# The experts behind the rounds: the first matrix one chunk further ahead of the second

## The chip, the cores and the metric

The kernel runs on one NeuronCore of a Trainium2 chip. The metric is device time in microseconds (us) of one execution; several executions are taken, and their median counts. The engines that matter here are TensorE (PE in the profile, with its weight loads as PEld), VectorE (DVE), ScalarE (ACT) and SyncE (SP), which issues the transfers. Each has its own instruction stream, works through it in order, and meets the others only at semaphores.

## What is computed

Four blocks run one after the other on 8 sequences of 256 tokens with 288 channels, in fp32. The last of them ends with a mixture of four experts, and this end is what matters here:

```
xf = xn.reshape(-1, C)
cw = ...                                  # top 2 of 4 gates, softmax, zero for the others
hmid = gelu(einsum('tc,ech->eth', xf, w1) + b1[:, None, :])     # C = 288 -> H = 1152
eo   = einsum('eth,ehc->etc', hmid, w2) + b2[:, None, :]        # 1152 -> 288
moe  = einsum('te,etc->tc', cw, eo).reshape(B, N, C)
return x + g_mlp[:, None, :] * moe
```

Every expert is computed for every token, and the weight `cw` (zero for two of the four) is applied to what it gives.

## The kernel before

The kernel is written out by hand: each engine has its own block (`block.tensor`, `block.scalar`, `block.vector`, `block.sync`, `block.gpsimd`), and the order of the calls in it is the order on the engine. fp32 products are made in three passes of a high and a low part (`hi*hi`, `hi*lo`, `lo*hi`), so most operands exist as `_hi` and `_lo`.

Rounds come first (attention of one sequence beside the MLP of another), until about 1564 us. Behind them lies the stage of the change: the list `MIX` (line 396) of 25 items `(e, b)`, expert and sequence. Item 0 is expert 0 on the last sequence, whose first matrix is still done in the last round; then come experts 1 to 3, each on all 8 sequences.

An item has a first matrix, `fc1` (lines 749 to 753), 288 to 1152 features, cut into five chunks k = 0 to 4 of two blocks of 128 features (chunk 4 has one block), seven matmuls of 256 columns (line 443) for a block: 14 in a chunk, 7 in chunk 4. Each chunk fills one PSUM bank. ScalarE's `gelus` (line 1385, activations at line 1390) reads the bank twice and writes `g_hi` and `gf`; VectorE's `split_g` (line 1795, subtraction at line 1800) then writes `g_lo`. The second matrix, `fc2_part` (lines 764 to 773), 1152 to 288 features, takes these chunks by halves j = 0, 1 of the tokens, three matmuls of 288 columns for each block and half (line 771): 12 in a chunk, 6 in chunk 4. It adds up over all five chunks in two banks, `fc2_0` and `fc2_1`, each opened by a small matmul that puts in the bias (line 767). VectorE then scales each bank (line 1976, result `tmp`), which empties it, and adds it to `x` (line 1983).

The eight PSUM banks go round in the order in which TensorE takes them (`Ring.take`, line 69). `fill` (line 432) takes the next bank and waits until what was in it eight takes ago has been read (`drained`). `full` (line 87) waits until a bank is filled, `empty` (line 91) until it is read. An item takes seven banks.

TensorE's loop (lines 928 to 948) goes, for item i: take the banks `fc2_0` and `fc2_1` of i, then for k = 0 to 4: `fc2` of i with chunk k, `fc1` of item i + 1 with chunk k. There is one `g_hi`, `gf` and `g_lo` for all items, so chunk k of i + 1 may be written only when `fc2` of i has read chunk k. TensorE works in order, so a bank `fc1_k` of i + 1 that is full says just that.

VectorE's loop (lines 1960 to 1984) goes, for item i: `split_g` of i + 1 for k = 0 to 3, then the scaling of `fc2_0` and `fc2_1` of i, then `split_g` of i + 1 for k = 4, then the two additions to `x`. ScalarE's loop is at lines 1493 to 1502. SyncE loads the tokens of all sequences for the experts (`m_hi`, `m_lo`, `m_c`; semaphores `m_in[b]`, lines 1091 to 1096) and the weights of the expert after next (lines 1100 to 1107).

Of the kernel before, what the change touches and what calls it, by code (L numbers as in the profile page):

```python
# [22 lines left out]
NB, S, C = 8, 256, 288  # L23
# [63 lines left out]
def full(eng, u):  # L87
    eng.wait_ge(u.filled, u.f)
# [6 lines left out]
def cond_seq(nc, a, out):  # L95
    with ExitStack() as ctx:
# [136 lines left out]
        m_hi = r.sb("m_hi", [P, 2, NB * S], F32R)  # L233
        m_lo = r.sb("m_lo", [P, 2, NB * S], F32R)
        m_c = r.sb("m_c", [3 * CC + 2, NB * S], F32R)

        class Weights:


            def __init__(self, w1_hi, w1_lo, w1_c, w1_raw, w1_c_raw, w2_hi, w2_lo, w2_raw, b2):  # L240
# [12 lines left out]
        sets = [Weights(w1_hi, w1_lo, w1_c, w1_raw, w1_c_raw, w2_hi, w2_lo, w2_raw, b2_r[0]),  # L253
                Weights(x1_hi, x1_lo, x1_c, x1_raw, x1_c_raw, x2_hi, x2_lo, x2_raw, b2_r[1])]
# [55 lines left out]
        def sem(name):  # L310
            return ctx.enter_context(nc.semaphore(name))
# [32 lines left out]
        w_lo = {k: sem(f"{k}_ready") for k in ("qkv", "wp", "w1", "w2")}  # L344
# [19 lines left out]
        m_in = [sem(f"m{b}_in") for b in range(NB)]  # L364
# [31 lines left out]
        MIX = [(0, NB - 1)] + [(e, b) for e in range(1, NE) for b in range(NB)]  # L396

        def mix_key(i):

            return ("mix",) + MIX[i] if i else NU - 1  # L400
# [20 lines left out]
        ring = Ring(ps, filled, drained)  # L421
# [4 lines left out]
        def _(pe):  # L426
# [5 lines left out]
            def fill(u, name, signals=True):  # L432

                d = ring.take(u, name, signals)
                wait(pe, d.drained, d.n - 1)
                return d

            def split_mm(dst, lhs, rhs):

                passes = [(lhs[a_][k], rhs[b_][k]) for k in range(2) for a_, b_ in ((0, 0), (0, 1), (1, 0))]  # L440
                passes.append((lhs[2], rhs[2]))
                for k, (l_, r_) in enumerate(passes):
                    last = mm(dst, lhsT=l_, rhs=r_, start=(k == 0), stop=(k == len(passes) - 1))  # L443
                return last

            def weight(hi, lo, c, a_, b_):
                return ([hi[:, k, a_:b_] for k in range(2)], [lo[:, k, a_:b_] for k in range(2)], c[:, a_:b_])
# [290 lines left out]
            def project(u):  # L738
                pe.wait_ge(o_ready, 2 * (u + 1))
                pe.wait_ge(w_lo["wp"], layer_of(u) + 1)  # L740
                for j in range(TT):
                    d = fill(u, f"proj{j}")
                    passes = [(o, w_, g) for g in range(NG) for o, w_ in ((o_hi, wp_hi), (o_hi, wp_lo), (o_lo, wp_hi))]
                    for k, (o, w_, g) in enumerate(passes):
                        last = mm(d.t[:, 0:C], lhsT=o[:, g, j * P:(j + 1) * P], rhs=w_[:, g, :],  # L745
                                  start=(k == 0), stop=(k == len(passes) - 1))
                    last.then_inc(d.filled, 1)

            def fc1(u, k, ws, hs):
                d = fill(u, f"fc1_{k}")  # L750
                for m in range(2 * k, min(2 * k + 2, HF)):
                    last = split_mm(d.t[:, (m % 2) * S:(m % 2 + 1) * S], weight(*ws, m * P, (m + 1) * P), hs)
                last.then_inc(d.filled, 1)
# [10 lines left out]
            def fc2_part(d, j, ks, g_hi_, g_lo_, hi, lo, b2):  # L764

                if 0 in ks:
                    mm(d.t[:, 0:C], lhsT=ones_4[0:2, :], rhs=b2[:, :], start=True, stop=False)  # L767
                for k in ks:
                    for m in range(2 * k, min(2 * k + 2, HF)):
                        for g_, w_ in ((g_hi_, hi), (g_hi_, lo), (g_lo_, hi)):  # L770
                            last = mm(d.t[:, 0:C], lhsT=g_[:, m, j * P:(j + 1) * P], rhs=w_[:, m, :],  # L771
                                      start=False, stop=(m == HF - 1 and g_ is g_lo_))
                return last
# [57 lines left out]
            for r in range(-1, NU + 1):  # L831
# [93 lines left out]
                if t is not None:  # L925
                    project(t)

            for i, (e, b) in enumerate(MIX):
                ws = sets[e % 2]
                after = MIX[i + 1] if i + 1 < len(MIX) else None  # L930
                pe.wait_ge(w_lo["w2"], 2 * (3 + e))
                ds = [fill(mix_key(i), f"fc2_{j}") for j in range(TT)]
                for k in range(5):
                    pe.wait_ge(g_ready, 5 * (NU - 1 + i) + k + 1)
                    for j in range(TT):
                        ins = fc2_part(ds[j], j, [k], g_hi, g_lo, ws.w2_hi, ws.w2_lo, ws.b2)
                        if k == 4:
                            ins.then_inc(ds[j].filled, 1)
                    if after:
                        e2, b2 = after  # L940
                        nx = sets[e2 % 2]
                        tok = slice(S * b2, S * (b2 + 1))
                        if k == 0:
                            if b2 == 0:
                                pe.wait_ge(w_lo["w1"], 2 * (3 + e2))
                            pe.wait_ge(m_in[b2], 48)
                        fc1(mix_key(i + 1), k, (nx.w1_hi, nx.w1_lo, nx.w1_c),
                            ([m_hi[:, q, tok] for q in range(2)], [m_lo[:, q, tok] for q in range(2)], m_c[:, tok]))


        @block.sync
# [294 lines left out]
        def _(act):  # L1246
# [63 lines left out]
            def high_with_bias(key, k, hi, raw, c_raw, tmp_):  # L1310

                act.wait_ge(raw_in[key], 16 * 5 * (k + 1))
                nc.scalar.activation(hi[:, :, :], raw[:, :, :], ACT.Copy).then_inc(w_hi[key], 1)
                nc.scalar.activation(tmp_[:, 0:c_raw.shape[1]], c_raw[:, :], ACT.Copy).then_inc(w_hi[key], 1)
# [5 lines left out]
            def high_w2(k, hi, raw):  # L1320
                act.wait_ge(raw_in["w2"], 16 * 2 * (k + 1))
                nc.scalar.activation(hi[:, :, :], raw[:, :, :], ACT.Copy).then_inc(w_hi["w2"], 1)
                wait(act, w_lo["w2"], 2 * k)
                nc.scalar.activation(b2_tmp[:, :], b2_raw[:, :], ACT.Copy).then_inc(w_hi["w2"], 1)
# [60 lines left out]
            def gelus(u, k, hi, f_):  # L1385
                d = ring(u, f"fc1_{k}")
                n = min(2, HF - 2 * k)
                full(act, d)
                for dst in (hi, f_):
                    last = nc.scalar.activation(dst[:, 2 * k:2 * k + n, :].rearrange("p m s -> p (m s)"), d.t[:, 0:n * S],  # L1390
                                                ACT.Gelu_apprx_tanh)
                last.then_inc(d.drained, 1)
# [100 lines left out]
            for i, (e, b) in enumerate(MIX):  # L1493
                if i == 0:
                    high_w2(3, x2_hi, x2_raw)
                if b == 2 and 0 < e < NE - 1:
                    to = sets[(e + 1) % 2]
                    high_with_bias("w1", 3 + e, to.w1_hi, to.w1_raw, to.w1_c_raw, x_tmp)
                    high_w2(3 + e, to.w2_hi, to.w2_raw)
                if i + 1 < len(MIX):  # L1500
                    for k in range(5):
                        gelus(mix_key(i + 1), k, g_hi, gf)


# [498 lines left out]
```

## Time and profile before

| | us |
|---|---|
| median of 3 runs | 1976.1 |
| lowest and highest of them | 1973.72, 1976.23 |
| the profiled execution's own time | 1986.86 |
| its span, first to last instruction | 1985.1 |
| mean granted TensorE clock in it | 0.934 of full speed |

The profile is of one execution, 10.8 us longer than the median of the runs. Times in its rows are from the start of its span. The rest of the profiled execution's time, 1.76 us, lies outside of the span. In its rows a bank of PSUM is called `bank`; weights of experts 1 and 3 are `x_hi`, `x_lo`, `x_c`, those of experts 0 and 2 `w_hi`, `w_lo`, `w_c`, and `ones` and `b` are the operands of the bias matmul. The start of a matmul against that of the one before is TensorE's pace; its duration is longer, as matmuls overlap.

### The profile page before, as it was taken

The page shows a single profiled execution, that of the slowest core. Times are in us where ns is not written, and L with a number is a line of the kernel's source. Part 1 is how long each engine was busy: PE and PEld are TensorE (multiplying, and loading weights), DVE is VectorE, ACT ScalarE, POOL GpSimd, SP SyncE. Part 2 cuts the span into 40 slices and gives each one's busy share as a digit, 9 for nine tenths or more (in the row PEclk, how much of TensorE's full clock was granted, in tenths as well). Part 3 has the DMA queues.
Part 4 walks back from the last instruction along what each step waited for, and adds up shares of the span by engine and source line. Part 5 has one row for each costly group of instructions (what it writes and reads, how often), then busy time and mean ns, then how long its engine had stood idle before and what let it go on. Part 6 is the DMA issues. An engine that isn't in the chain of part 4 may idle for free.

```text
span 1985.1 us, 35011 instructions
## 1 busy us (share of the span) xinstructions
PE 1743.6 (88%) x14072; PEld 1469.3 (74%) x14072; DVE 1048.3 (53%) x2213; ACT 867.3 (44%) x1692; POOL 294.6 (15%) x673
## 2 busy tenths in 40 slices
PE   5987888889888888798899999999988899999998
PEld 4646766667666767677777777777776799999998
DVE  2146755667566765466665655665555442242222
ACT  1155444553455444545544555434445342243322
POOL 2032333334443353000000000000000000000000
PEclk8688999998999999899998989989998899999999
DMA  9200000000001100000010200000001600200001
GB/s 242 72 2 9 8 7 7 2 7 8 27 6 47 34 7 2 7 8 7 7 32 14 67 14 20 20 20 20 7 14 53 210 10 10 70 9 8 16 28 30
DMA packets 40877, 58.99 MB, mean 30 GB/s; under 512 B 5000, under 2 KB 34595, under 8 KB 40720
## 3 DMA queue, kind: packets, MB, share of 16 engines
q1 hardware_dynamic: 40720, 56.77, 10.4%
q8 instruction: 115, 1.88, 0.4%
q14 instruction: 42, 0.34, 0.1%
HBM read 48.88 MB, written 7.48 MB: 28 GB/s over the span
## 4 chain that ended last, share of the span: by engine, by line
PE 67%; DVE 12%; ACT 11%; issue 8%; POOL 1%; DMA 1%; SPq 0%; POOLq 0%; DVEq 0%; ACTq 0%
PE bank L443 23%; PE bank L771 17%; PE bank L745 4%; PE bank L647 4%; ACT pT L1376 4%; DVE mx L1751 3%; PE bank L682 3%; PE bank L716 3%; PE bank L462 3%; DVE g_lo L1800 2%; ACT g_hi L1390 2%; PE bank L430 2%; PE bank L767 2%; ACT gf L1390 2%; PE bank L701 1%
## 5 line engine op out<-in xcount | busy, mean ns | idle before, releaser
L1800 DVE TENSOR_TENSOR g_lo<-gf,g_hi 128x512 fp32r<-128x512 f32 (+1 forms) x240 | 155.7, 658 | 360.9 <-ACT gf L1390 360.6
L1390 ACT ACTIVATE g_hi<-bank 128x512 fp32r<-128x512 f32 (+1 forms) x240 | 133.5, 556 | 392.7 <-PE bank L443 391.4
L1751 DVE TENSOR_REDUCE mx<-bank 128x2 f32<-128x512 f32 x384 | 243.6, 679 | 36.4 <-PE bank L682 36.1
L1376 ACT ACTIVATE pT<-bank 128x512 f32<-128x512 f32 x384 | 197.2, 616 | 51.0 <-PE bank L701 50.4
L771 PE MATMUL bank<-w_hi,g_hi 128*128 128x288 f32 x576 | 181.1, 314 | 0.0
L1141 POOL TENSOR_TENSOR rstd<-var_eps,mhalf 128x2 f32<-128x2 f32 x48 | 37.8, 787 | 940.2 <-DVE var_eps L1709 940.2
L771 PE MATMUL bank<-w_lo,g_hi 128*128 128x288 f32 x576 | 174.2, 302 | 0.0
L771 PE MATMUL bank<-w_hi,g_lo 128*128 128x288 f32 x576 | 173.9, 302 | 0.0
L1359 ACT ACTIVATE stack_q<-bank 119x512 fp32r<-119x512 f32 x96 | 57.2, 596 | 259.8 <-PE bank L647 259.7
L682 PE MATMUL bank<-stack_k,stack_q 54*128 54x256 f32 x768 | 102.0, 336 | 55.4 <-ACT stack_q L1359 36.1
L443 PE MATMUL bank<-h_hi,w_hi 128*128 128x256 f32 x432 | 138.1, 320 | 0.0
L1390 ACT ACTIVATE gf<-bank 128x512 f32<-128x512 f32 (+1 forms) x240 | 132.4, 552 | 0.0
L443 PE MATMUL bank<-h_hi,w_lo 128*128 128x256 f32 x432 | 127.6, 295 | 0.0
L682 PEld LDWEIGHTS bank<-stack_k,stack_q 54*128 54x128 f32 x768 | 68.0, 200 | 80.0 <-ACT stack_q L1359 44.7
L443 PE MATMUL bank<-h_lo,w_hi 128*128 128x256 f32 x432 | 127.2, 294 | 0.0
L647 PE MATMUL bank<-qk_hi,place 108*128 108x256 f32 (+1 forms) x384 | 117.2, 330 | 3.2 <-DVE mx L1751 2.1
L716 PE MATMUL bank<-pT,vaug 128*32 128x256 f32 x1536 | 108.7, 404 | 12.7 <-ACT pT L1376 10.8
L771 PEld LDWEIGHTS bank<-w_hi,g_hi 128*128 128x128 f32 x576 | 112.4, 195 | 9.5 <-issue 0.7
L771 PEld LDWEIGHTS bank<-w_lo,g_hi 128*128 128x128 f32 x576 | 112.6, 195 | 0.0
L771 PEld LDWEIGHTS bank<-w_hi,g_lo 128*128 128x128 f32 x576 | 112.5, 195 | 0.0
L647 PE MATMUL bank<-qk_lo,place 108*128 108x256 f32 (+1 forms) x384 | 103.5, 294 | 0.0
L1729 DVE CAST h_hi<-hf_ab 128x512 fp32r<-128x512 f32 x48 | 20.5, 427 | 155.2 <-ACT hf_c L1344 154.5
(318 smaller groups left out, 4746.8 us busy)
## 6 DMA issues: line engine op xcount, KB each, us to landing
gates<-gate_rows SPq DMA_DIRECT2D x72, 144.0 KB, 3.3
w_raw<-in_L_cond_w SPq DMA_DIRECT2D x3, 1296.0 KB
w_raw<-in_L_cond_w SPq DMA_DIRECT2D x3, 1152.0 KB
x_raw<-in_L_cond_w SPq DMA_DIRECT2D x2, 1296.0 KB
x<-in_x SPq DMA_DIRECT2D x1, 2304.0 KB, 17.0
x_raw<-in_L_cond_w SPq DMA_DIRECT2D x2, 1152.0 KB
out_x<-x SPq DMA_DIRECT2D x8, 288.0 KB, 2.5
wrot<-in_L_cond_W SPq DMA_DIRECT2D x1, 2268.0 KB
```

What stands on the lines that cost most here:

```text
L443: last = mm(dst, lhsT=l_, rhs=r_, start=(k == 0), stop=(k == len(passes) - 1))
L462: last = mm(dst, lhsT=w_ if feature else c_, rhs=c_ if feature else w_, start=(k == 0), stop=(k == 2))
L647: last = mm(d.t[:, m * S:(m + 1) * S], lhsT=place[0:rows, j, c, :], rhs=part[0:rows, grp // 2 % 2, grp % 2 * S:(grp % 2 + 1) * S], start=( ...
L682: ins = mm(ds[hd].t[:, j * S:(j + 1) * S], lhsT=stack_q[lo:lo + HR, p, j * P:(j + 1) * P], rhs=stack_k[lo:lo + HR, p, :], start=True, stop ...
L716: last = mm(d.t[32 * k:32 * k + 32, g % 2 * S:(g % 2 + 1) * S], lhsT=vaug[:, j, HG * g + k, :], rhs=pT[:, g % 2, k, j * S:(j + 1) * S], st ...
L745: last = mm(d.t[:, 0:C], lhsT=o[:, g, j * P:(j + 1) * P], rhs=w_[:, g, :], start=(k == 0), stop=(k == len(passes) - 1))
L771: last = mm(d.t[:, 0:C], lhsT=g_[:, m, j * P:(j + 1) * P], rhs=w_[:, m, :], start=False, stop=(m == HF - 1 and g_ is g_lo_))
L1359: nc.scalar.activation(dst, src, ACT.Copy).then_inc(d.drained, 1)
L1376: nc.scalar.activation(pT[:, g % 2, h % HG, :], d.t[:, :], ACT.Exp, scale=SCALE).then_inc(d.drained, 1)
L1390: last = nc.scalar.activation(dst[:, 2 * k:2 * k + n, :].rearrange("p m s -> p (m s)"), d.t[:, 0:n * S], ACT.Gelu_apprx_tanh)
L1751: v.tensor_reduce(mx[:, hd, p, :], d.t[:, :].rearrange("p (j s) -> p j s", j=TT), AX.X, ALU.max, negate=True)\
L1800: v.tensor_tensor(lo, f, f32(hi), ALU.subtract).then_inc(g_ready, 1)
```

## The change

TensorE does chunk 0 of `fc1` of item 1 ahead of the loop, and in the loop `fc2` with chunk k is followed by `fc1` with the chunk after the one that followed before: chunk k + 1 of item i + 1, and behind `fc2` with chunk 4 chunk 0 of item i + 2. So at the border between items i and i + 1 chunk 0 of item i + 2 stands between `fc2` with chunk 4 of item i and the taking of the two banks of item i + 1; at the last border, ahead of item 24, there is no such chunk. The waits on the first matrix's weights and on the tokens (`w_lo["w1"]`, `m_in`) go with chunk 0. A full bank of chunk k no longer says that `fc2` has read the old chunk k, so ScalarE's gelu of chunk k also waits until the next chunk's bank is full, and that of chunk 4 until `fc2_1` of item i is.

```diff
+            def mix_fc1(i, k):
+                e, b = MIX[i]
+                ws = sets[e % 2]
+                tok = slice(S * b, S * (b + 1))
+                if k == 0:
+                    if b == 0:
+                        pe.wait_ge(w_lo["w1"], 2 * (3 + e))
+                    pe.wait_ge(m_in[b], 48)
+                fc1(mix_key(i), k, (ws.w1_hi, ws.w1_lo, ws.w1_c),
+                    ([m_hi[:, q, tok] for q in range(2)], [m_lo[:, q, tok] for q in range(2)], m_c[:, tok]))
+
+            mix_fc1(1, 0)
             for i, (e, b) in enumerate(MIX):
                 ws = sets[e % 2]
-                after = MIX[i + 1] if i + 1 < len(MIX) else None
                 pe.wait_ge(w_lo["w2"], 2 * (3 + e))
                 ds = [fill(mix_key(i), f"fc2_{j}") for j in range(TT)]
                 for k in range(5):
@@ -936,16 +947,9 @@
                         ins = fc2_part(ds[j], j, [k], g_hi, g_lo, ws.w2_hi, ws.w2_lo, ws.b2)
                         if k == 4:
                             ins.then_inc(ds[j].filled, 1)
-                    if after:
...
-                        fc1(mix_key(i + 1), k, (nx.w1_hi, nx.w1_lo, nx.w1_c),
-                            ([m_hi[:, q, tok] for q in range(2)], [m_lo[:, q, tok] for q in range(2)], m_c[:, tok]))
+                    i2, k2 = (i + 1, k + 1) if k < 4 else (i + 2, 0)
+                    if i2 < len(MIX):
+                        mix_fc1(i2, k2)
@@ -1499,6 +1503,7 @@
                 if i + 1 < len(MIX):
                     for k in range(5):
+                        full(act, ring(mix_key(i + 1), f"fc1_{k + 1}") if k < 4 else ring(mix_key(i), "fc2_1"))
                         gelus(mix_key(i + 1), k, g_hi, gf)
```

## Rows read from the trace of the kernel before

**Rows 1.** The page: TensorE's share, its busy tenths and clock in 40 slices, the chain.
```profile
PE 1743.6 (88%) x14072; PEld 1469.3 (74%) x14072; DVE 1048.3 (53%) x2213; ACT 867.3 (44%) x1692; POOL 294.6 (15%) x673
...
PE   5987888889888888798899999999988899999998
...
PEclk8688999998999999899998989989998899999999
...
PE 67%; DVE 12%; ACT 11%; issue 8%; POOL 1%; DMA 1%; SPq 0%; POOLq 0%; DVEq 0%; ACTq 0%
```

**Rows 2.** TensorE's waits from 1560 us to the end: us in total, times, longest.
```profile
PE bank L767 <- DVE tmp L1976: 21.5, 24, 0.9
```

**Rows 3.** Timeline of TensorE over one border: start, duration, what, idle time before.
```profile
1696.58 0.29 PE L443 MATMUL bank<-m_c,x_c 98*128 98x256 f32 x1
1696.70 0.30 PE L771 MATMUL bank<-x_hi,g_hi 128*128 128x288 f32 x1
...
1697.51 0.28 PE L443 MATMUL bank<-m_hi,x_hi 128*128 128x256 f32 x1
...
1698.22 0.28 PE L443 MATMUL bank<-m_c,x_c 98*128 98x256 f32 x1
1699.40 0.37 PE L767 MATMUL bank<-b,ones 2*128 2x288 f32 x1 [0.89 <-DVE tmp L1976]
```

**Rows 4.** Timeline of ScalarE over the same border.
```profile
1696.90 0.60 ACT L1390 ACTIVATE g_hi<-bank 128x512 fp32r<-128x512 f32 x1 [2.17 <-PE bank L443]
1697.39 0.59 ACT L1390 ACTIVATE gf<-bank 128x512 f32<-128x512 f32 x1
1698.55 0.38 ACT L1390 ACTIVATE g_hi<-bank 128x256 fp32r<-128x256 f32 x1 [0.56 <-PE bank L443]
```

**Rows 5.** Timeline of VectorE over the same border.
```profile
1698.02 0.69 DVE L1800 TENSOR_TENSOR g_lo<-gf,g_hi 128x512 fp32r<-128x512 f32 x1 [2.57 <-ACT gf L1390]
1698.63 0.94 DVE L1976 SCALAR_TENSOR_TENSOR tmp<-bank,cw,gates 128x288 f32<-128x288 f32 x2
```

**Rows 6.** Timeline of TensorE: waiting bias matmuls of items 1, 2, 3 and 24.
```profile
1581.36 0.36 PE L767 MATMUL bank<-b,ones 2*128 2x288 f32 x1 [0.89 <-DVE tmp L1976]
...
1599.51 0.36 PE L767 MATMUL bank<-b,ones 2*128 2x288 f32 x1 [0.89 <-DVE tmp L1976]
...
1616.16 0.36 PE L767 MATMUL bank<-b,ones 2*128 2x288 f32 x1 [0.89 <-DVE tmp L1976]
...
1970.92 0.36 PE L767 MATMUL bank<-b,ones 2*128 2x288 f32 x1 [0.89 <-DVE tmp L1976]
```

**Rows 7.** Windows: length, busy us (count) of PE to POOL, clock, DMA share, GB/s.
```profile
1553.00:1564.60 11.60, 11.60 (x71) 11.50 (x71) 4.17 (x14) 4.06 (x9) 0.00 (x0) 0.71 0.90 281
1564.00:1567.00 3.00, 3.00 (x20) 2.41 (x19) 1.14 (x3) 2.97 (x6) 0.00 (x0) 1.00 1.12 323
...
1585.00:1586.00 1.00, 1.00 (x6) 1.00 (x6) 0.00 (x0) 0.00 (x0) 0.00 (x0) 0.50 0.91 294
...
1974.00:1975.00 1.00, 1.00 (x6) 1.00 (x6) 0.00 (x0) 0.00 (x0) 0.00 (x0) 0.50 0.01 1
1602.00:1612.00 10.00, 10.00 (x82) 10.00 (x81) 1.87 (x3) 3.26 (x6) 0.00 (x0) 1.00 0.06 15
```

**Rows 8.** Timeline of TensorE where the rounds end and item 0 begins.
```profile
1564.48 0.28 PE L443 MATMUL bank<-h_c,w_c 98*128 98x256 f32 x1
1564.69 0.39 PE L767 MATMUL bank<-b,ones 2*128 2x288 f32 x1
...
1567.23 0.28 PE L443 MATMUL bank<-m_hi,x_hi 128*128 128x256 f32 x1
```

**Rows 9.** Timeline of SyncE's queue: first store, second-matrix weights, sequence 0's last load.
```profile
1553.77 0.35 SPq L1052 DMA_DIRECT2D m_hi_rows<-h_hi  x1
...
1555.13 0.39 SPq L982 DMA_DIRECT2D x_raw<-in_L_cond_w  x1
...
1557.68 0.73 SPq L1096 DMA_DIRECT2D m_c<-m_c_rows  x1
```

More of the change, by code:

```diff
@@ L938, in _ @@
                             ins.then_inc(ds[j].filled, 1)
-                    if after:
[L940 to L946, printed above, removed]
-                        fc1(mix_key(i + 1), k, (nx.w1_hi, nx.w1_lo, nx.w1_c),
-                            ([m_hi[:, q, tok] for q in range(2)], [m_lo[:, q, tok] for q in range(2)], m_c[:, tok]))
+                    i2, k2 = (i + 1, k + 1) if k < 4 else (i + 2, 0)
+                    if i2 < len(MIX):
+                        mix_fc1(i2, k2)
         @block.sync
```

## Prediction

> **What bounds the kernel now.** I read the page first: TensorE is busy for 88% of the span, the slices of the last fifth read 9 but for one 8 and the end, and the chain that ended last runs through TensorE for 67% [rows 1]. So a change in this stage is worth what it takes off TensorE's own line. Next TensorE's waits over the stage of the experts: there is a single one, the bias matmul of line 767 that waits for VectorE's `tmp`, 24 times, 21.5 us in all, never longer than 0.9 [rows 2]. Twenty-four is the number of borders between the 25 items. The ring says which bank it is: `fc2_1` of item i takes the bank in which `fc2_0` of item i - 1 was, and that one is empty only when VectorE has scaled it.
>
> The timelines of one border show what is late. The last matmul of chunk 3 of `fc1` starts at 1696.58 [rows 3]; ScalarE's gelu starts 0.32 us behind that and its second pass at 1697.39 ends at 1697.98 [rows 4]; VectorE's subtraction starts at 1698.02 and the scaling, which stands behind it in VectorE's order, at 1698.63 [rows 5]; the bias matmul comes at 1699.40 [rows 3]. So the bank is free **2.82 us after the start of chunk 3's last matmul** (1699.40 - 1696.58), although `fc2_0` itself was done long before. In these 2.82 us TensorE has only six matmuls of `fc2` (1696.70 to 1697.51) and the seven of chunk 4, whose last starts at 1698.22 [rows 3]. Without a wait a bias matmul follows 0.21 us behind the last matmul of `fc1`, as at the start of item 0 (1564.48 to 1564.69) [rows 8]. So the border loses 1699.40 - 1698.22 - 0.21 = **0.97 us**.
>
> The third thing is the clock. Five times the granted clock falls to 0.50, which is the level of 1.2 GHz; the windows at 1585 and 1974 us are in the first and the last of these [rows 7]. Each lies behind a waiting bias matmul (these two behind those at 1581.36 and 1970.92 [rows 6]), in a time in which TensorE is busy again without a pause. An item from border to border takes 16.65 us (1599.51 to 1616.16), and one with a fall 18.15 (1581.36 to 1599.51) [rows 6]: **a fall costs 1.50 us**. Four lie in items 1 to 23, the fifth behind the last border, in item 24.
>
> **The change part by part.** No matmul, activation or transfer is added or removed; only the order on TensorE moves, and 120 waits are added on ScalarE.
>
> *The border.* Now chunk 4 stands ahead of the last six matmuls of `fc2`, and chunk 0 of the item after next behind them. The gelu of chunk 3 waits for chunk 4's bank, so its 2.82 us count from chunk 4's last matmul. Behind this matmul TensorE has the six of `fc2` (the next `fc1` matmul 0.93 us on, 1697.51 - 1696.58) and the 14 of chunk 0. Seven matmuls take six steps from 1697.51 to 1698.22, 0.118 each [rows 3], so the last of 14 starts at 0.93 + 13 x 0.118 = 2.47 and the bias matmul is due at 2.47 + 0.21 = 2.68. The bank is free at 2.82. What is left of the stall is 0.14 instead of 0.97: **0.83 us saved at a border**, seven matmuls' worth, and not all of it, since the added wait moves VectorE's work by half a chunk as well. There are 23 such borders: 19.1 us.
>
> *The last border.* Ahead of item 24 there is no chunk 0 to put in, while chunk 4 has moved ahead of the gelu's start: the bias matmul is due at 0.93 + 0.21 less one step, some 1.0, and stalls 1.8. That is 0.83 more than now. **Net of waits: 22 x 0.83 = 18.3 us.**
>
> *The clock.* Where the bias matmul comes without a wait the only pair of this stage, at 1564 to 1567, has the clock at 1.00; ten us of matmuls without a border, 1602 to 1612, have it too [rows 7]. Falls follow waits, and the waits at 23 borders nearly go. I take the four falls of items 1 to 23 as gone, **6.0 us** (bounds: none gone, 0, and the fifth too, 7.5), and leave the fifth, as its border stalls longer.
>
> The Trainium skill, "TensorE: Matmul & The Clock Gate", section "A second HAM failure mode: psum-queue depth-cycling", reports that short idle times between groups of matmuls that cycle through PSUM banks make the clock swing between its two levels. By it falls can stay, as the border still has three short gaps around the bias matmuls; that result is the first rival below.
>
> *The waits on ScalarE.* At each chunk it waits on two banks in place of one, and behind it stand only its own later gelus, and VectorE's subtraction, scaling and, through that, TensorE's bias matmul. For k = 0 to 2 the wait ends where the old one did: the old one came after `fc2` with chunk k and `fc1` with chunk k, the new one after `fc2` with chunk k and `fc1` with chunk k + 1. For k = 4 it ends with `fc2_1`, while the gelu of chunk 3 still runs, so this gelu follows directly; its subtraction stands behind the two scalings and is used an item later. The price of one more wait that is met already is not in a row of ScalarE. TensorE's bias matmul of item 0 has four waits that are met, and its 0.21 us is what the gap is worth without [rows 8]: nothing. At the other end stands a whole release across engines: from the end of the first scaling (two take 0.94 from 1698.63 on, so about 1699.1) to the bias matmul at 1699.40, 0.3 [rows 3, 5], of which a wait is a part. So 0 to 0.3 at each of 23 borders, 0 to 7 us; it can't gain, as it only adds. I take 0, as the nearer row, a met wait, says.
>
> The Trainium skill, "Advanced Engine Details and Errata", section "Network/Comms", gives 50 to 100 ns for a sequencer's read of a semaphore's value. As an estimate from that figure the 23 waits would cost 1.2 to 2.3 us, and the time would be some 1953 to 1954.
>
> *Chunk 0 of item 1, ahead of item 0.* It moves from 1567.23 to about 1564.60 [rows 8], and needs the tokens of sequence 0. If these land just at 1567.23, this costs 2.63 us; if before 1564.60, nothing. Ahead of their end SyncE's queue holds three stores (the tiles' sizes make 610 KB), the second matrix's weights (1298 KB) and these loads (610 KB), the first issued at 1553.77 and the last at 1557.68 [rows 9], 2.58 million bytes in all. By 1564.60 the queue has moved 11.6 us x 281 GB/s = 3.26 million [rows 7]. If it works in order they are there, and I take 0.
>
> *The rest.* The first weights of the next expert are asked for one chunk earlier, but are made four items (67 us) ahead, and the transfers that wait for `fc1_4` and `fc2_1` keep their place. Chunk 0 takes the bank of chunk 4 of the item before, which the short gelu at 1698.55 emptied an item earlier [rows 4]. Nothing.
>
> **Sum.** 18.3 + 6.0 = 24.3 us. The profiled execution's span would go from 1985.1 to 1960.8 and its own time from 1986.86 to 1962.6. The runs' median lies 10.8 below that execution's; I take the same 24.3 off it: 1976.1 - 24.3 = **1951.8 us**.
>
> **The rivals.**
>
> *The falls of the clock stay.* Only the waits are saved: 1976.1 - 18.3 = 1957.8. For it: only five of 24 equal waits have a fall behind them, so the wait alone doesn't decide. Against it: none lies elsewhere in the stage.
>
> *The wait only moves.* If the gelu's new wait delayed VectorE by a whole chunk of `fc1` (14 matmuls, 1.65 us) in place of half a one, the cover of chunk 0 would be eaten up and the time would stay 1976. Against it: behind `fc2` with chunk 3 comes chunk 4, with seven matmuls only.
>
> *Slower: the clock falls at every border.* With fuller work TensorE may be held at 0.50 more often, behind the bias matmuls of items 1 to 24. Each fall more costs 1.50; from 5 + 18.3 / 1.5 = 17 falls on the change loses, and with all 24 the time is 1976.1 - 18.3 + 19 x 1.5 = 1986.3. Against it: the 10 us at 1602 without a pause have 1.00 [rows 7].
>
> **How the numbers follow.** The forecast has 0.70, the falls that stay 0.22, the wait that only moves 0.04, the slower case 0.04. Downwards, with a stall that vanishes wholly (23 x 0.14 = 3.2 us more) and the fifth fall gone, the time is 1947.1; upwards the full price of the waits gives 1951.8 + 7 = 1958.8, the late tokens 2.6, and the falls that stay 1957.8, which don't all come together. With the spread of the runs (2.5 us) the range is 1946 to 1961. What can be told from no change is about 0.2%, 4 us. Faster 0.92, within it 0.04, slower 0.04.
>
> **What would show it.** Right: items of 15.8 us from border to border; the wait of line 767 for `tmp` with some 3 to 5 us in all, the last one about 1.8; the gelu of chunk 3 0.3 us behind the last matmul of chunk 4; the clock at 1.00 through items 1 to 23. Wrong: items of 15.8 with falls between them (first rival); a wait for `tmp` that is still near 0.9 at each border (second); more than five stretches at 0.50 (third); a wait at about 1564 for `m_hi` or `m_c` (the tokens); a gelu that starts 0.4 us or more behind its matmul (the price of the added wait).

## The result, and the profile after

The changed kernel takes **1947.6 us** (median of 4 runs, 1946.95 to 1952.82); the kernel before, run beside it on the same chip, 1976.2 (4 runs, 1973.72 to 1985.72). The ratio is 0.9853, with a 95% interval from 0.9819 to 0.9887. The forecast was 1951.8 and its range 1946 to 1961: the direction and the main mechanism came as forecast, and the time lies 4.2 us below its sum.

The profiled execution of after has an own time of 1947.75 us and a span of 1945.9. Its page (TensorE's share, the clock in 40 slices, the chain by engine), which answers to [rows 1]:

```profile
PE 1724.3 (89%) x14072; PEld 1453.4 (75%) x14072; DVE 1048.8 (54%) x2213; ACT 866.2 (45%) x1692; POOL 295.0 (15%) x673
...
PEclk8688999998998898899999999999989899999999
...
PE 69%; DVE 11%; ACT 9%; issue 7%; POOL 2%; DMA 1%; SPq 0%; POOLq 0%; DVEq 0%; ACTq 0%
```

TensorE's timeline at five places, which answers to [rows 3, 6, 8] (the gelu is now line 1394, the subtraction 1805, the scaling 1981):

```profile
1554.00 0.29 PE L443 MATMUL bank<-h_c,w_c 98*128 98x256 f32 x1
1554.12 0.29 PE L443 MATMUL bank<-m_hi,x_hi 128*128 128x256 f32 x1
...
1555.68 0.28 PE L443 MATMUL bank<-m_c,x_c 98*128 98x256 f32 x1
1555.89 0.40 PE L767 MATMUL bank<-b,ones 2*128 2x288 f32 x1
...
1571.73 0.36 PE L767 MATMUL bank<-b,ones 2*128 2x288 f32 x1
...
1587.55 0.36 PE L767 MATMUL bank<-b,ones 2*128 2x288 f32 x1
...
1663.82 0.28 PE L443 MATMUL bank<-m_c,x_c 98*128 98x256 f32 x1
1663.94 0.30 PE L771 MATMUL bank<-x_hi,g_hi 128*128 128x288 f32 x1
...
1664.74 0.28 PE L443 MATMUL bank<-m_hi,x_hi 128*128 128x256 f32 x1
...
1666.30 0.28 PE L443 MATMUL bank<-m_c,x_c 98*128 98x256 f32 x1
1666.64 0.37 PE L767 MATMUL bank<-b,ones 2*128 2x288 f32 x1
...
1714.07 0.37 PE L767 MATMUL bank<-b,ones 2*128 2x288 f32 x1
...
1729.81 0.37 PE L767 MATMUL bank<-b,ones 2*128 2x288 f32 x1
...
1933.04 0.29 PE L771 MATMUL bank<-x_hi,g_lo 128*128 128x288 f32 x1
1933.26 0.39 PE L767 MATMUL bank<-b,ones 2*128 2x288 f32 x1
```

What is to be seen: no bias matmul carries a wait any more, and TensorE's waits over this stage have no row at all where [rows 2] had 21.5 us. At the border at 1666 the bias matmul comes 0.34 us behind the last matmul of chunk 0 (1666.30 to 1666.64), 0.13 more than the 0.21 of a gap without a wait (1555.68 to 1555.89). The 3.0 us that 23 such borders still lose stand in these gaps; the profile counts none of them as a wait. Items take 15.82 us in expert 1 (1571.73 to 1587.55), where they took 16.65.

ScalarE and VectorE at that border, and VectorE at the last one, which answer to [rows 4, 5]:

```profile
1664.14 0.60 ACT L1394 ACTIVATE g_hi<-bank 128x512 fp32r<-128x512 f32 x1 [1.34 <-PE bank L443]
1664.63 0.59 ACT L1394 ACTIVATE gf<-bank 128x512 f32<-128x512 f32 x1
1665.11 0.39 ACT L1394 ACTIVATE g_hi<-bank 128x256 fp32r<-128x256 f32 x1
```

```profile
1665.26 0.69 DVE L1805 TENSOR_TENSOR g_lo<-gf,g_hi 128x512 fp32r<-128x512 f32 x1 [1.74 <-ACT gf L1394]
1665.87 0.94 DVE L1981 SCALAR_TENSOR_TENSOR tmp<-bank,cw,gates 128x288 f32<-128x288 f32 x2
...
1934.30 0.94 DVE L1981 SCALAR_TENSOR_TENSOR tmp<-bank,cw,gates 128x288 f32<-128x288 f32 x2
```

The chain is the one of before: gelu, subtraction, scaling, bias matmul. Only what TensorE does meanwhile has changed: six matmuls of `fc2` and fourteen of `fc1`, in place of six and seven.

The window over the stage (length, busy us and count of each engine, mean clock, DMA share, GB/s), which answers to [rows 7]:

```profile
1554.00:1941.00 387.00, 385.56 (x2913) 369.80 (x2911) 131.19 (x232) 135.27 (x257) 0.00 (x0) 1.00 0.14 40
```

The mean clock is 1.00 here, up to the last matmuls: no fall is left.

**Where the time went.** From the last `fc1` matmul of the rounds to the span's end the stage took 1985.1 - 1564.48 = 420.6 us before [rows 8] and takes 1945.9 - 1554.00 = 391.9 now: 28.7 us less, and the medians differ by 28.6. So all of it lies in this stage. The two profiled executions also reach the stage 10.5 us apart. That belongs to the scatter of the rounds, not to the gain: the profiled executions below reach it between 1558.8 (e1) and 1569.1 (e9) with TensorE's old order and between 1548.0 (e3) and 1563.3 (e10) with the new one, and the medians leave nothing for it. Below, "the stage" is this length; it tells more than a median, as the rounds' scatter is not in it.

### The profile page after: what moved, and what is told of

It is laid out like the page before. It is cut to its first block, busy times and chain, and to the rows that moved or that the text cites. A ratio compares the mean times of both kernels' runs of the same rounds, so it can differ in the third digit from the quotient of the medians.

```text
span 1945.9 us, 35131 instructions
## 1 busy us (share of the span) xinstructions
PE 1724.3 (89%) x14072; PEld 1453.4 (75%) x14072; DVE 1048.8 (54%) x2213; ACT 866.2 (45%) x1692; POOL 295.0 (15%) x673
## 4 chain that ended last, share of the span: by engine, by line
PE 69%; DVE 11%; ACT 9%; issue 7%; POOL 2%; DMA 1%; SPq 0%; POOLq 0%; DVEq 0%; ACTq 0%
PE bank L443 23%; PE bank L771 18%; PE bank L647 4%; PE bank L745 4%; ACT pT L1380 4%; DVE mx L1756 3%; PE bank L682 3%; PE bank L462 3%; PE bank L716 2%; DVE g_lo L1805 2%; PE bank L430 2%; PE bank L767 2%; PE bank L701 2%; PE bank L502 1%; ACT g_hi L1394 1%
```

## The experiments

Each median stands beside that of the kernel before on the same chip.

**e1. The other end of the chain.** The kernel before, with VectorE's scaling put ahead of chunk 3's subtraction; TensorE's order and ScalarE's waits are as before.

```diff
-                    for k in range(4):
+                    for k in range(3):
                         mix_split_g(i + 1, k)
...
                 if i + 1 < len(MIX):
+                    mix_split_g(i + 1, 3)
                     mix_split_g(i + 1, 4)
```

> The kernel before, with one edit on VectorE alone: the scaling of fc2_0 and fc2_1 of item i comes ahead of the subtraction of chunk 3 of item i + 1. Theory (the border waits because the scaling stands behind chunk 3's subtraction, and the falls of the clock come from that wait): the bank is free about 1.5 us after the start of chunk 3's last matmul (fc2_0 full at about 0.7, a scaling of 0.51, 0.26 to the matmul), the bias matmul is due at 1.85, so no wait of line 767 for tmp, items of 15.7 us instead of 16.65, no fall of the clock in the stage: 24 x 0.97 + 5 x 1.5 = 30.8 us less, some 1945. Rival (TensorE's order is what gains, by running further ahead): no gain, about 1976.

1946.5 us beside 1976.4, ratio 0.9847 (0.9822 to 0.9872); the stage takes 390.4, without a fall. TensorE's and VectorE's timelines at a border:

```profile
1684.49 0.28 PE L443 MATMUL bank<-m_c,x_c 98*128 98x256 f32 x1
1684.70 0.40 PE L767 MATMUL bank<-b,ones 2*128 2x288 f32 x1
```

```profile
1683.66 0.94 DVE L1976 SCALAR_TENSOR_TENSOR tmp<-bank,cw,gates 128x288 f32<-128x288 f32 x2 [1.95 <-PE bank L771]
1684.52 0.68 DVE L1800 TENSOR_TENSOR g_lo<-gf,g_hi 128x512 fp32r<-128x512 f32 x1
```

The scaling now ends its idle time on `fc2`'s own bank, runs ahead of the subtraction, and the bias matmul has its gap of 0.21. So the wait of before was the place of the scaling in VectorE's order, and nothing else: two edited lines on VectorE bring what the change brings.

**e2. Both together.** The changed kernel with the edit of e1.

> The changed kernel with the same edit on VectorE. Theory: the 0.13 us that each of 23 borders still loses goes (items of 15.69 instead of 15.82), 23 x 0.13 = 3.0 us: about 1944.6, and the same as the kernel before with this edit, within 2 us. Rival (the two edits add up): clearly less than either alone, by 20 us or more.

1946.9 beside 1976.4, ratio 0.9847 (0.9821 to 0.9872); the stage takes 390.5, 1.4 us less than after, not the 23 x 0.13 = 3.0 expected: an item of experts 1 and 3 is 0.10 shorter (15.72 for 15.82), and one of expert 2 is 0.04 longer (15.77 for 15.73). The two edits take away the same wait and don't add up.

**e3. The changed kernel again**, beside e1 and e2.

> The changed kernel once more, unchanged, on the chip of the runs beside it: 1947.6, items of 15.8 us, no fall of the clock in the stage if the falls come from the waits (theory); one or more falls, at other places, if they come by chance (rival).

1945.9, ratio 0.9853 (0.9824 to 0.9881); the stage takes 391.8, with items of 15.82 and no fall. Between e1, e2 and this one the medians can't choose.

**e4. The cover taken away.** The changed kernel with chunk 0 of i + 1 taken behind the banks of i, not ahead of them. Chunk 4 stays ahead of `fc2`'s last six.

```diff
-            mix_fc1(1, 0)
             for i, (e, b) in enumerate(MIX):
...
                 ds = [fill(mix_key(i), f"fc2_{j}") for j in range(TT)]
+                if i + 1 < len(MIX):
+                    mix_fc1(i + 1, 0)
...
-                    i2, k2 = (i + 1, k + 1) if k < 4 else (i + 2, 0)
-                    if i2 < len(MIX):
-                        mix_fc1(i2, k2)
+                    if k < 4 and i + 1 < len(MIX):
+                        mix_fc1(i + 1, k + 1)
```

> The changed kernel with chunk 0 of fc1 of item i + 1 put back behind the taking of item i's two banks, so that fc1 still runs one chunk ahead of fc2 within an item and ScalarE's waits stay, but nothing stands at the border between the last six fc2 matmuls and the bias matmul. Theory (the cover at the border is the gain): the bank is free 2.82 us after chunk 4's last matmul, the bias matmul is due at 1.0, a stall of 1.8 at each of 24 borders, items of 17.5 us, slower than the kernel before by 24 x 0.83 = 20 us and more where the clock falls behind more borders than 5: 1996 or above. Rival (running ahead within the item gains): 1950 or less.

2057.5 beside 1976.4, ratio 1.0404 (1.0366 to 1.0442), far above what was expected; the stage takes 502.9. TensorE's waits (total, times, longest), and the window over the stage:

```profile
PE bank L443 <- DVE tmp L1981: 47.1, 23, 2.1
PE bank L767 <- DVE tmp L1981: 1.7, 1, 1.7
```

```profile
1551.00:2048.00 497.00, 448.16 (x2905) 420.92 (x2904) 131.52 (x232) 134.72 (x255) 0.00 (x0) 0.86 0.11 31
```

The wait is 2.1 us at each of 23 borders, not the 1.8 expected, as the edit also moves the ring by one bank there: chunk 0 now takes the bank of `fc2_1` of the item before, and waits for the second scaling in place of the first. The clock falls at every border: a mean of 0.86 over 497 us is up to 0.14 x 497 = 70 us of TensorE's time. With the 48.8 of waits that would be up to 118, more than the 111 that the stage grew by, as the part of a fall that lies in a wait costs nothing. Chunk 0 is the cover, then, and the miss was for the most part the clock: the expectation had priced the waits, and put no size on falls at each of them.

**e5 and e6. The wait put back in steps.** The changed kernel with one (e5) or two (e6) subtractions of 512 columns more on VectorE, ahead of chunk 3's; their results go into buffers that nobody reads. Of e5:

```diff
-            def mix_split_g(i, k):
+            def mix_split_g(i, k, again=0):
+                empty(dve, ring(mix_key(i), f"fc1_{k}"))
...
+                for to in (...)[0:again]:
+                    v.tensor_tensor(to, f, f32(hi), ALU.subtract)
...
-                        mix_split_g(i + 1, k)
+                        mix_split_g(i + 1, k, 1 if k == 3 else 0)
```

> The changed kernel; VectorE does chunk 3's subtraction once more into a buffer that nobody reads, ahead of the real one, so that the scaling comes some 0.61 us later (the step between the subtraction and the scaling in the kernel before) at each border. TensorE's and ScalarE's order stay as changed. Both theories: 23 borders lose 0.61 more each, 14.0 us, items of 16.43. Theory (a fall of the clock comes from the wait at a border, and more of them with longer waits: none at 0.13, 5 at 0.97, nearly all at 2.2): some falls come back, 1 to 5, 1.5 to 7.5 us: 1946.5 + 14.0 + 1.5 to 7.5, or 1962 to 1968. Rival (the falls went with the old order of TensorE, whatever the waits): none, 1960.5.

> The same with two such subtractions: 0.61 + 0.65 later, the wait at 23 borders some 1.4 us, longer than the 0.97 of the kernel before. Waits alone 23 x 1.26 = 29 us, 1975.5. Theory: more falls than the 5 of the kernel before, 7 to 20, 10 to 30 us on top: 1986 to 2006, so slower than the kernel before, although its waits are only 0.4 us longer at a border. Rival: no falls, 1975.5, the same as the kernel before.

e5: 1967.2 beside 1978.0, ratio 0.9931 (0.9902 to 0.996); stage 405.7. e6: 1979.6 beside 1978.0, ratio 1.002 (0.9996 to 1.0044); stage 420.3. TensorE's waits of e5, then of e6, and e6's window:

```profile
PE bank L767 <- DVE tmp L1987: 15.3, 23, 0.7
```

```profile
PE bank L767 <- DVE tmp L1987: 29.1, 23, 1.3
```

```profile
1562.00:1978.00 416.00, 386.82 (x2915) 370.85 (x2913) 160.49 (x281) 135.33 (x257) 0.00 (x0) 1.00 0.14 38
```

e5's stage grew by 405.7 - 391.9 = 13.8 us and e6's by 28.4: the waits, for all but a microsecond, since neither has a fall. (e5's median is 19.6 above after's, but its interval, 0.9902 to 0.996 of 1978, begins at 1959 and takes in 1947.6 + 13.8 = 1961.4.) So a microsecond of wait at the border costs a microsecond, and the profiled execution of e6 waits longer than the kernel before did without one fall. That the longer wait brings more falls, which the theory said, is wrong for these two.

**e7. ScalarE's half alone.** The kernel before with the line that the change adds on ScalarE.

```diff
                     for k in range(5):
+                        full(act, ring(mix_key(i + 1), f"fc1_{k + 1}") if k < 4 else ring(mix_key(i), "fc2_1"))
                         gelus(mix_key(i + 1), k, g_hi, gf)
```

> The kernel before with ScalarE's added waits alone, TensorE's order as it was. Theory (what sets the border is 2.82 us from the matmul that lets chunk 3's gelu go): it goes with chunk 4's last matmul, which stands right ahead of the bias matmul; the wait is 2.6 us in place of 0.97 at 24 borders, 39 us, and with waits of that length the clock falls behind nearly every border, which cost some 50 us where the wait was 2.2: 2050 to 2080. Rival (an added wait on ScalarE is hidden, as ScalarE is idle two thirds of the time): 1976.

2047.7 beside 1978.0, ratio 1.036 (1.0291 to 1.0429); stage 487.1. TensorE's waits, and its timeline at a border:

```profile
PE bank L767 <- DVE tmp L1977: 60.9, 24, 2.6
```

```profile
1601.99 0.28 PE L443 MATMUL bank<-m_c,x_c 98*128 98x256 f32 x1
1604.81 0.36 PE L767 MATMUL bank<-b,ones 2*128 2x288 f32 x1 [2.53 <-DVE tmp L1977]
```

Here the gelu of chunk 3 starts behind chunk 4, as in the changed kernel, but TensorE has nothing left to do meanwhile. From the matmul that lets it go to the bias matmul it is 2.82 us again (1601.99 to 1604.81), as before [rows 3] and after (1663.82 to 1666.64). The waits grew by 60.9 - 21.5 = 39.4, and 19 of 24 borders have a fall; together the stage is 66.5 longer. The waits on ScalarE bring nothing by themselves; it is TensorE's order that covers what they cost.

**e8. The missing item's bank.** The changed kernel with one more take of a bank at the last border, where the chunk 0 of an item 25 would be.

```diff
                     if i2 < len(MIX):
                         mix_fc1(i2, k2)
+                    elif i2 == len(MIX) and k2 == 0:
+                        fill("last", "none", signals=False)
```

> The changed kernel; at the last border, where no chunk 0 is left, TensorE takes one bank and fills nothing into it, so that the ring turns on as at the other borders and fc2_1 of item 24 takes the bank of fc2_0 of item 23. Theory (the last border is free of a wait since without chunk 0 the ring stands one bank back, and fc2_1 of item 24 takes the bank of chunk 0 of item 24, which is long empty): now a wait of line 767 for tmp of 1.8 us at the last border alone, and perhaps a fall of the clock behind it: 1.8 to 3.3 us more in the span behind the rounds. Rival (the last border is free for another reason): no wait there.

1954.7 beside 1978.0, ratio 0.9889 (0.9835 to 0.9944); stage 394.3, 2.4 more than after; the gap at the last border, 2.02 in place of 0.22, is 1.8 of it, and the rest is four items of expert 2 that take 15.88 in place of 15.73. TensorE's timeline at the last border:

```profile
1941.93 0.29 PE L771 MATMUL bank<-x_hi,g_lo 128*128 128x288 f32 x1
1943.95 0.36 PE L767 MATMUL bank<-b,ones 2*128 2x288 f32 x1 [1.73 <-DVE tmp L1983]
```

The wait that the prediction put at the last border (1.8) appears, 1.73 us, once the ring is where the prediction thought it was.

**e9 to e11. When does the clock fall?** e9 is the kernel before again. e10 gives the changed kernel items of 16.65 us, as those before; e11 gives the kernel before items as long as e6's. Both by subtractions on idle buffers ahead of chunk 3's: of 512 and 152 columns in e10, of 312 in e11. Of e11:

```diff
+            def more_work(i):
+                empty(dve, ring(mix_key(i), "fc1_3"))
+                idle_ = xn[1][:, :, :].rearrange("p j c -> p (j c)")
+                v.tensor_tensor(..., idle_[:, 0:312], idle_[:, 0:312], ALU.subtract)
...
-                    for k in range(4):
+                    for k in range(3):
                         mix_split_g(i + 1, k)
+                    more_work(i + 1)
+                    mix_split_g(i + 1, 3)
```

> The kernel before, unchanged, to see a second profiled execution of it: the median of the runs beside it; 24 waits of 0.9. Theory A (a fall of the clock depends on where in time the border comes, and so on the item's length of 16.65, besides the wait): 3 to 6 falls in the stage again, as the items have the same length. Theory B (the five falls were of that one execution): another number, perhaps none.

> The changed kernel; VectorE does two subtractions on idle buffers, 512 and 152 columns wide, ahead of chunk 3's, so that the scaling comes 0.8 us later and the wait at 23 borders is 0.96 and the items have 16.65, as in the kernel before. Waits alone: 23 x 0.83 = 19 us, 1965. Theory A: 3 to 6 falls, some 6 us: 1971, within 2 us of the kernel before less the two free ends (0.97 at the last border and its fall). Theory C (the falls belong to TensorE's old order): no falls, 1965.

> The kernel before; VectorE does a subtraction of 312 columns on idle buffers ahead of chunk 3's, some 0.39 us more, so that the wait at 24 borders is 1.36 and the items have about 17.03, as in the run with the wait of 1.35, in which the clock never fell. Waits alone: 24 x 0.39 = 9.4 us more. Theory A: no falls, 7.5 us less: the same as the kernel before within 2 us, 9.4 - 7.5 = 1.9 more. Theory C: 5 falls or more, as the order is the old one: 9 us more or above. Theory D (longer waits, more falls): 7 to 20 falls, 12 to 32 us more.

Beside 1975.2: e9 1975.3 (0.9995, 0.9958 to 1.0032), e10 1972.4 (0.9997, 0.9974 to 1.0019), e11 1982.1 (1.0028, 0.9999 to 1.0057). Stages: 420.8, 413.6 and 423.5. TensorE's waits of e9, e10 and e11:

```profile
PE bank L767 <- DVE tmp L1976: 21.6, 24, 1.0
```

```profile
PE bank L767 <- DVE tmp L1989: 20.5, 23, 0.9
```

```profile
PE bank L767 <- DVE tmp L1983: 31.0, 24, 1.3
```

e9 has five falls again, behind the borders ahead of items 8, 12, 17, 20 and 24, where the kernel before had them behind those ahead of items 1, 13, 17, 21 and 24: two borders are the same. Windows in the third and the fifth of e9:

```profile
1859.00:1860.00 1.00, 1.00 (x7) 1.00 (x6) 0.00 (x0) 0.00 (x0) 0.00 (x0) 0.50 0.57 102
1978.00:1979.00 1.00, 1.00 (x6) 1.00 (x5) 0.00 (x0) 0.00 (x0) 0.00 (x0) 0.50 0.70 248
```

e10 has the same wait and the same items in the new order, and one fall; e11 has the old order with a longer wait, and one fall. Neither the order nor the length of the items gave the numbers that they should have given by themselves. But these are counts of one execution each. The stage of e10 is 7.2 us shorter than that of e9, while over all runs e10's ratio to the kernel before is 0.9997, with an interval that reaches down to some 5 us less. So its runs probably don't all have as few falls as the profiled one.

**e12. A longer wait in the new order.** The changed kernel with three subtractions of 512 columns, in the place of e10's.

> The changed kernel; three subtractions of 512 columns ahead of the real one, the wait at 23 borders 1.96 and the items 17.65 without falls: 23 x 1.83 = 42 us, 1988.5 from the waits alone. Theory A: a wait as long as this meets most or part of the borders: 8 to 23 falls, 12 to 45 us on top (2000 to 2033). Theory C: no falls, 1988.5.

2020.5 beside 1975.2, ratio 1.0235 (1.0164 to 1.0307); stage 462.5. TensorE's timeline of bias matmuls:

```profile
1588.10 0.36 PE L767 MATMUL bank<-b,ones 2*128 2x288 f32 x1 [1.85 <-DVE tmp L1990]
...
1605.72 0.37 PE L767 MATMUL bank<-b,ones 2*128 2x288 f32 x1 [1.86 <-DVE tmp L1990]
...
1624.86 0.37 PE L767 MATMUL bank<-b,ones 2*128 2x288 f32 x1 [1.86 <-DVE tmp L1990]
...
1679.22 0.41 PE L767 MATMUL bank<-b,ones 2*128 2x288 f32 x1 [1.86 <-DVE tmp L1990]
...
1699.79 0.48 PE L767 MATMUL bank<-b,ones 2*128 2x288 f32 x1 [1.86 <-DVE tmp L1990]
```

An item takes 17.62 us (1588.10 to 1605.72), 19.14 with a fall (1605.72 to 1624.86) and 20.57 where the fall is about twice as long (1679.22 to 1699.79): 1.5 and 2.95 more. The windows show the two falls, and the rest of the longer item at full clock:

```profile
1608.00:1611.00 3.00, 3.00 (x16) 3.00 (x15) 3.00 (x3) 0.66 (x2) 0.00 (x0) 0.50 0.20 53
1679.22:1685.00 5.78, 5.78 (x22) 5.07 (x23) 1.24 (x4) 0.00 (x0) 0.00 (x0) 0.52 0.09 26
1687.00:1699.00 12.00, 10.93 (x88) 10.72 (x86) 4.47 (x7) 4.45 (x10) 0.00 (x0) 1.00 0.01 1
```

Twelve of 23 borders have a fall. The new order doesn't keep the clock up: with a wait of 1.9 us it falls there, too.

All of this in one table; the wait at a border is what TensorE loses, the gap without a wait taken off, and the items are those of experts 1 and 3 without a fall, but for the last three rows, where they go up to those with the longest falls. Falls are counted in one execution of each kernel:

| kernel | lost at a border, us | item, us | falls / borders with it | stage, us |
|---|---|---|---|---|
| after, e3 | 0.13 | 15.82 | 0 / 23 | 391.9, 391.8 |
| e1, e2 | 0 | 15.71, 15.72 | 0 / 24, 0 / 23 | 390.4, 390.5 |
| e5 | 0.73 | 16.42 | 0 / 23 | 405.7 |
| e10 | 0.96 | 16.65 | 1 / 23 | 413.6 |
| before, e9 | 0.97 | 16.65 | 5, 5 / 24 | 420.6, 420.8 |
| e6 | 1.33 | 17.03 | 0 / 23 | 420.3 |
| e11 | 1.36 | 17.04 | 1 / 24 | 423.5 |
| e12 | 1.9 | 17.62 to 20.6 | 12 / 23 | 462.5 |
| e4 | 2.1 | 18.5 to 21.3 | 24 in all | 502.9 |
| e7 | 2.6 | 18.3 to 21.1 | 19 / 24 | 487.1 |

## Why the prediction was right, and where it was not

**The border: right.** The 2.82 us from the matmul that lets chunk 3's gelu go to the bias matmul stood in three kernels to the hundredth at the borders shown, and 0.13 of the stall is left where 0.14 was forecast. That VectorE's order holds the bank back is shown by e1, and that chunk 0 is what covers it by e4. The term of 0.83 a border fits the items of experts 1 and 3. Seven items of expert 2 went from 16.73 us (1716.13 to 1732.86) to 15.74 (1714.07 to 1729.81), 0.99 each; the two rows of before, from TensorE's timeline:

```profile
1716.13 0.36 PE L767 MATMUL bank<-b,ones 2*128 2x288 f32 x1 [0.91 <-DVE tmp L1976]
...
1732.86 0.36 PE L767 MATMUL bank<-b,ones 2*128 2x288 f32 x1 [0.90 <-DVE tmp L1976]
```

So the items with the 23 borders gave 16 x 0.83 + 7 x 0.99 = 20.2 in place of 19.1. The 0.16 more are not the border's: the gap ahead of the bias matmul shrank by 0.83 there too (from 1.19 to 0.36), and the rest is TensorE's pace within the item, where twelve matmuls of `fc2` take 1.57 us for 1.60. Nor does this pace go with the new order. In it e2 has items of 15.77 in expert 2, and e8 some of 15.73 and some of 15.88, while e11 has both 16.97 and 17.12 in the old one. What sets it is open.

**The last border: wrong.** "Ahead of item 24 there is no chunk 0 to put in ... and stalls 1.8. That is 0.83 more than now." There is no wait: the bias matmul comes at 1933.26, 0.22 behind the matmul ahead of it, a whole microsecond before the scaling of item 23's banks starts (1934.30). The step counted the work that was missing and forgot that a chunk which isn't made takes no bank, either. So `fc2_1` of item 24 is the seventh take behind `fc2_0` of item 23, not the eighth, and gets the bank of item 24's own chunk 0, empty long since. e8 puts the take back, and the wait with it (1.73). In place of a loss of 0.83 there is a gain of the whole 0.97: 1.8 us off.

**The clock: four of its five falls.** The prediction took four as gone and kept the fifth, "as its border stalls longer"; that border doesn't stall, and the fifth is gone too: 7.5 in place of 6.0 us. The step rests on the one above and fell with it.

With these three the sum is 20.2 + 0.97 + 7.5 = 28.7, the stage's 28.7. The measured 1947.6 lies near the 1947.1 that the prediction named for its low end, and that is in part luck: of what it put there the fifth fall came true (1.5), but the stall did not vanish wholly (3.2); the last border (1.8) and expert 2's pace (1.1) stood in for it.

**The added waits on ScalarE: right, nothing.** Chunk 3's gelu starts 0.32 us behind chunk 4's last matmul (1663.82 to 1664.14), as it did behind its own before [rows 3, 4], and the short gelu follows it directly (1665.11). The Trainium skill's "Advanced Engine Details and Errata", section "Network/Comms", gives 50 to 100 ns for a read of a semaphore's value; the trace shows nothing of that size here, so the 1.2 to 2.3 us estimated from it were not paid. As e7 shows, what the waits do cost lies in when they end: without the new order on TensorE, 70 us with the falls that come with them.

**Chunk 0 of item 1: right, nothing.** Its first matmul follows the rounds' last by 0.12 us (1554.00 to 1554.12), so the tokens were there.

**The rivals.** With falls that stay it would have been 1957.8; the stage has a clock of 1.00, so this one is out, and so is the slower case, a fall at every border. The three short gaps around the bias matmuls are still there, without a fall behind them. The Trainium skill's "TensorE: Matmul & The Clock Gate", section "A second HAM failure mode: psum-queue depth-cycling", tells of clocks that swing with short idle times between groups of matmuls on cycling banks: the trace of after has nothing of it, while in those of e4, e7 and e12, with waits of 1.9 to 2.6 us, the clock does go to 0.50 and back to 1.00 at half of the borders or more. The third rival, the wait that only moves, is out with the 0.13 that is left of it; e7 shows what it would look like, as there the added waits move the chain, and no cover is put under it.

**What stays open.** Which of the waits in between bring a fall. None was seen where the border loses 0.13 us or nothing (after, e1, e2, e3), and half of the borders or more have one at 1.9 and above. But in between the number is 0 of 23 at 0.73, 1 of 23 and 5 of 24 at nearly the same 0.96, and 0 and 1 at 1.33 and 1.36: not the length of the wait alone, nor TensorE's order, nor the item's length sorts these, as far as one execution each can tell. That the falls are gone where the wait is gone is shown, and in the old order too (e1). But e5, which keeps 0.73 us of wait in the new order, has none either, and e10, with the wait of before in the new order, has one. So how much of the wait had to go for the clock's 7.5 us, and whether the new order has a part in them, stays open, as does why the kernel before had five falls and not none or twenty.

## What to carry to other kernels

Where an engine waits for a buffer, ask whose program order frees it: here either end would do, other work of the waiting engine put ahead of the wait (the change) or an earlier release on the other one (e1, two edited lines), and the two don't add up. Where buffers go round in a ring, count the takes at the last item as well as the work, since what is left out shifts which buffer comes next. And price a wait of TensorE together with its clock: of the 28.7 us won here 7.5 were the clock's, and in e4 the falls cost more than the waits did (of 111 us the waits make 49, and the 62 that are left go to the falls).

## What the runs showed of the hardware that was not expected

A wait that is repeated at every border can cost a second time: behind waits of 2.1 us (e4) TensorE ran at 0.50 often enough that the mean clock over 497 us was 0.86, though VectorE and ScalarE had no more work than before. And the number of falls doesn't simply grow with the wait: in the executions profiled, waits of 1.33 us (e6) brought none where waits of 0.97 (before, e9) brought five each time, three of them at other borders.
